# State-space stages: output multiplies and a quarter of the input multiplies on GpSimd, first columns of the decays kept at zero

### What does this kernel compute?

```python
# for each sequence, position t, inner channel e, state n
dA[t, e, n] = exp(delta[t, e] * A[e, n])
u[t, e, n] = dx[t, e] * Bm[t, n]
h[t, e, n] = dA[t, e, n] * h[t - 1, e, n] + u[t, e, n]      # h[-1] = 0
y[t, e] = sum over n of h[t, e, n] * Cm[t, n]
```

### What was edited?

VectorE no longer multiplies the states by C: ScalarE copies the spread row of C from PSUM to SBUF (into the LOG buffer, which is free in these stages), and GpSimd multiplies the states by it. For every fourth state (n % 4 == 3) ScalarE also copies the row of B and GpSimd makes the input. The first column of each sequence in the two decay buffers is set to zero once, Exp writes only the columns behind it, and the reset of each state is gone. TensorE spreads the rows of state n + 2 before it waits for the products of state n. The scan signals its own end. In the steps of both layers the calls are adapted to that.

```diff
--- before.py
+++ after.py
@@ -1571,9 +1571,11 @@
         spare = [k.XN[:, i * CHH * GT:(i + 1) * CHH * GT, :].rearrange("p (i t) d -> p i (t d)", i=CHH) for i in range(4)]
         self.u, self.hc = spare[0:2], spare[2:4]
         self.h = [s.sb(f"h{i}", [P, CHH, GROUP]) for i in range(2)]
-        self.zeros = s.sb("zeros", [P, CHH, BPG])
+        self.c_rows = [flat(k.LOG[:])[:, i * GROUP:(i + 1) * GROUP] for i in range(2)]
+        self.b_rows, self.pool_u_ready, self.b_ready = flat(k.LOG[:])[:, 2 * GROUP:3 * GROUP], s.sem("pool_u_ready"), s.sem("b_ready")
         self.split_ready, self.y_ready = s.sem("split_ready"), s.sem("y_ready")
-        self.spread_ready, self.da_ready, self.reset = s.sem("spread_ready"), s.sem("da_ready"), s.sem("reset")
+        self.spread_ready, self.da_ready, self.h_ready, self.c_ready = s.sem("spread_ready"), s.sem("da_ready"), s.sem("h_ready"), s.sem("c_ready")
+        self.starts_ready, self.u_ready = s.sem("starts_ready"), s.sem("u_ready")
         self.hc_ready, self.added_up = s.sem("hc_ready"), s.sem("added_up")
 
     def pe_spread(self, pe, g, par, n):
@@ -1587,11 +1589,14 @@
 
     def pe_state(self, pe, g, par, n, first, last_group):
 
-        pe.wait_ge(self.hc_ready, g * NST + (n + 1))
+
+        pe.wait_ge(self.u_ready, g * (NST - 4) + (n + 1 - (n + 1) // 4))
+        pe.wait_ge(self.c_ready, g * NST + (n + 1))
         if n + 2 < NST:
             self.pe_spread(pe, g, par, n + 2)
         elif not last_group:
             self.pe_spread(pe, g + 1, 1 - par, n + 2 - NST)
+        pe.wait_ge(self.hc_ready, g * NST + (n + 1))
         if n == 0 and not first:
             pe.wait_ge(self.y_ready, g)
         for i in range(CHH):
@@ -1599,17 +1604,44 @@
         last.then_inc(self.added_up, 1)
 
     def act_state(self, act, g, par, n, first):
+
+        if n >= 2 or not first:
+            act.wait_ge(self.h_ready, g * NST + (n - 1))
+        for i in range(CHH):
+            last = self.nc.scalar.activation(self.da[n % 2][:, i, :, 1:], self.delta[par][:, i, :].rearrange("p (b t) -> p b t", b=BPG)[:, :, 1:],
+                                             ACT.Exp, scale=self.a[:, i * NST + n:i * NST + n + 1])
+        last.then_inc(self.da_ready, 1)
+        act.wait_ge(self.spread_ready, g * NST + (n + 1))
+        if n % 4 == 3:
+            if n > 3 or not first:
+                act.wait_ge(self.pool_u_ready, g * 4 + n // 4)
+            self.nc.scalar.copy(self.b_rows, self.spread[:, 2 * (n % 2), :]).then_inc(self.b_ready, 1)
         if n >= 2 or not first:
             act.wait_ge(self.hc_ready, g * NST + (n - 1))
-        for i in range(CHH):
-            last = self.nc.scalar.activation(self.da[n % 2][:, i, :, :].rearrange("p b t -> p (b t)"), self.delta[par][:, i, :], ACT.Exp,
-                                             scale=self.a[:, i * NST + n:i * NST + n + 1])
-        last.then_inc(self.da_ready, 1)
-
-    def pool_state(self, pool, g, n):
-        pool.wait_ge(self.da_ready, g * NST + (n + 1))
-        starts = self.da[n % 2][:, :, :, 0]
-        self.nc.gpsimd.tensor_tensor(starts, starts, self.zeros[:], ALU.mult).then_inc(self.reset, 1)
+        self.nc.scalar.copy(self.c_rows[n % 2], self.spread[:, 2 * (n % 2) + 1, :]).then_inc(self.c_ready, 1)
+
+    def pool_starts(self):
+        for i in range(2):
+            last = self.nc.gpsimd.memset(self.da[i][:, :, :, 0:1], 0.0)
+        last.then_inc(self.starts_ready, 1)
+
+    def pool_input(self, pool, g, par, n):
+
+        pool.wait_ge(self.b_ready, g * 4 + (n // 4 + 1))
+        pool.wait_ge(self.h_ready, g * NST + (n - 1))
+        b = self.b_rows.rearrange("p (a t) -> p a t", a=1).to_broadcast([P, CHH, GROUP])
+        self.nc.gpsimd.tensor_tensor(self.u[n % 2], self.dx[par][:], b, ALU.mult).then_inc(self.pool_u_ready, 1)
+
+    def pool_state(self, pool, g, par, n, first):
+        if n % 4 == 2:
+            self.pool_input(pool, g, par, n + 1)
+
+        if n >= 2 or not first:
+            pool.wait_ge(self.added_up, g * NST + (n - 1))
+        pool.wait_ge(self.c_ready, g * NST + (n + 1))
+        pool.wait_ge(self.h_ready, g * NST + (n + 1))
+        c = self.c_rows[n % 2].rearrange("p (a t) -> p a t", a=1).to_broadcast([P, CHH, GROUP])
+        self.nc.gpsimd.tensor_tensor(self.hc[n % 2], self.h[n % 2][:], c, ALU.mult).then_inc(self.hc_ready, 1)
 
     def pool_split(self, pool, par, part):
 
@@ -1627,24 +1659,21 @@
     def dve_input(self, dve, g, par, n):
 
         dve.wait_ge(self.spread_ready, g * NST + (n + 1))
-        self.nc.vector.tensor_tensor(self.u[n % 2], self.dx[par][:], self.over_halves(n, 0), ALU.mult)
-
-    def over_halves(self, n, i):
-        return self.spread[:, 2 * (n % 2) + i, :].rearrange("p (a t) -> p a t", a=1).to_broadcast([P, CHH, GROUP])
+        b = self.spread[:, 2 * (n % 2), :].rearrange("p (a t) -> p a t", a=1).to_broadcast([P, CHH, GROUP])
+        self.nc.vector.tensor_tensor(self.u[n % 2], self.dx[par][:], b, ALU.mult).then_inc(self.u_ready, 1)
 
     def dve_state(self, dve, g, par, n, first):
 
-        nc = self.nc
         dve.drain()
-        dve.wait_ge(self.reset, g * NST + (n + 1))
-        nc.vector.tensor_tensor_scan(self.h[n % 2][:].rearrange("p i t -> p (i t)"), self.da[n % 2][:].rearrange("p i b t -> p (i b t)"),
-                                     self.u[n % 2].rearrange("p i t -> p (i t)"), 0.0, ALU.mult, ALU.add)
-        if n + 1 < NST:
+        if n % 4 == 3:
+            dve.wait_ge(self.pool_u_ready, g * 4 + (n // 4 + 1))
+        dve.wait_ge(self.da_ready, g * NST + (n + 1))
+        if n >= 2 or not first:
+            dve.wait_ge(self.hc_ready, g * NST + (n - 1))
+        self.nc.vector.tensor_tensor_scan(self.h[n % 2][:].rearrange("p i t -> p (i t)"), self.da[n % 2][:].rearrange("p i b t -> p (i b t)"),
+                                          self.u[n % 2].rearrange("p i t -> p (i t)"), 0.0, ALU.mult, ALU.add).then_inc(self.h_ready, 1)
+        if n + 1 < NST and n % 4 != 2:
             self.dve_input(dve, g, par, n + 1)
-        dve.drain()
-        if n >= 2 or not first:
-            dve.wait_ge(self.added_up, g * NST + (n - 1))
-        nc.vector.tensor_tensor(self.hc[n % 2], self.h[n % 2][:], self.over_halves(n, 1), ALU.mult).then_inc(self.hc_ready, 1)
 
 
 def over_pairs(engine, count, step):
...
@@ both layers, GpSimd @@
-            nc.gpsimd.memset(scan.zeros[:], 0.0)
+            scan.pool_starts()
...
-                    scan.pool_state(pool, g, n)
+                    scan.pool_state(pool, g, par, n, first)
@@ both layers, VectorE, ahead of the first group @@
+            dve.wait_ge(scan.starts_ready, 1)
```

### What does the profiler show before the change?

The page is one execution under the profiler, slowest core; times in us unless marked ns, Lnnn a source line. Parts: engine busy times, 40 slices in busy tenths (PEclk is TensorE's granted clock), DMA queues, the critical chain, the costliest instruction groups (busy, mean ns, idle before and its releaser), DMA issues. The chain is left out here.

```text
span 6814.4 us, 75627 instructions
## 1 busy us (share of the span) xinstructions
PE 4064.4 (60%) x21844; PEld 2496.9 (37%) x21844; DVE 4152.4 (61%) x7364; ACT 2209.6 (32%) x3858; POOL 1328.9 (20%) x1425
## 2 busy tenths in 40 slices
PE   5755647566654488544666653688735647555474
PEld 4555447222223233231222212344423436534364
DVE  3334643799984577536888885555556635555454
ACT  2322223333321377313333323233232224333242
POOL 0033043122212355330111110000000040200402
PEclk8777668678776699776776775799855769877698
DMA  2012012000001222021000000000000011100111
GB/s 75 1 56 61 0 42 72 16 0 0 0 3 52 75 87 72 11 62 41 0 0 0 0 0 2 16 0 0 0 2 2 0 34 36 44 8 1 41 37 48
DMA packets 224785, 170.31 MB, mean 25 GB/s; under 512 B 27371, under 2 KB 211538, under 8 KB 223650
## 3 DMA queue, kind: packets, MB, share of 16 engines
q1 hardware_dynamic: 204066, 125.44, 6.3%
q0 software_dynamic: 20480, 41.98, 2.1%
HBM read 92.02 MB, written 74.45 MB: 24 GB/s over the span
## 5 line engine op out<-in xcount | busy, mean ns | idle before, releaser
L1598 PE MATMUL s_l_attn_a_y_ps<-XN,c_ident 128*128 128x512 f32 x1024 | 691.0, 813 | 28.6 <-DVE s_l_attn_a_y L1854 12.2
L1640 DVE TENSOR_TENSOR_SCAN s_l_attn_a_h<-s_l_attn_a_da,XN 128x1024 f32<-128x1024 f32 x256 | 588.1, 2297 | 115.3 <-POOL s_l_attn_a_da L1612 95.6
L1605 ACT ACTIVATE s_l_attn_a_da<-s_l_attn_a_delta,s_l_attn_a_a 128x512 f32<-128x512 f32 x512 | 338.7, 713 | 691.6 <-DVE XN L1647 655.9
L613 PE MATMUL s_l_ffn_ffn_down<-down,s_l_ffn_ffn_hid 128*128 x2944 | 425.8, 285 | 206.5 <-DVE s_l_ffn_ffn_hid L485 184.2
L1584 PE MATMUL s_l_attn_a_spread<-s_l_attn_a_parts,s_l_attn_a_pick 96*128 96x512 bf16 x512 | 198.1, 478 | 575.5 <-DVE XN L1647 559.9
L559 POOL DMA_INDIRECT s_l_ffn_ffn_back<-slots_y,s_l_ffn_ffn_slots x320 | 302.9, 947 | 910.1 <-DMA slots_y<-PICK 616.0
L1612 POOL TENSOR_TENSOR s_l_attn_a_da<-s_l_attn_a_da,s_l_attn_a_zeros 128x4 f32<-128x4 f32 x256 | 218.5, 854 | 1317.1 <-ACT s_l_attn_a_da L1605 1146.6
L613 PEld LDWEIGHTS s_l_ffn_ffn_down<-down,s_l_ffn_ffn_hid 128*128 128x128 f32 x2944 | 362.9, 192 | 255.6 <-issue 254.1
L472 DVE COPY s_l_ffn_ffn_xt<-s_l_ffn_ffn_turned 128x128 f32<-128x128 f32 x416 | 121.1, 291 | 548.6 <-PE s_l_ffn_ffn_turned L594 547.0
L605 PE MATMUL s_l_ffn_ffn_up<-s_l_ffn_ffn_xt,s_l_ffn_ffn_own_w 128*128 128x128 f32 x2944 | 411.3, 282 | 7.0 <-DVE s_l_ffn_ffn_own_w L405 4.7
L551 POOL DMA_INDIRECT slots_x<-XN,s_l_ffn_ffn_slots x320 | 313.9, 981 | 386.4 <-DVE s_l_ffn_ffn_slots L449 290.6
(11 more groups left out here) (627 smaller groups left out, 8783.8 us busy)
## 6 DMA issues: line engine op xcount, KB each, us to landing
XNT<-slots_x SPq DMA_DIRECT2D x32, 640.0 KB, 6.1
slots_y<-LOG SPq DMA_DIRECT2D x16, 640.0 KB, 4.3
slots_y<-PICK SPq DMA_DIRECT2D x16, 640.0 KB, 4.3
s_l_attn_b_qr<-s_l_attn_b_q_rows SPq DMA_DIRECT2D x64, 144.0 KB
s_l_attn_b_kr<-s_l_attn_b_k_rows SPq DMA_DIRECT2D x64, 144.0 KB
XNT<-slots_x SPq DMA_DIRECT2D x8, 768.0 KB, 6.2
slots_x<-XN,s_l_ffn_ffn_slots POOLq DMA_INDIRECT x320, 2.2
s_l_ffn_ffn_back<-slots_y,s_l_ffn_ffn_slots POOLq DMA_INDIRECT x320, 2.5
```

The source lines that it names most:

```text
L613: last = nc.tensor.matmul(down[j % 2][:], hid[j % 3][:, c, :], w2[:, bass.ds(first + c * D, D)], start=(c == 0), stop=(c == chunks - 1))
L1598: last = self.nc.tensor.matmul(self.y_ps[:, i, :], self.k.ident[:], self.hc[n % 2][:, i, :], start=(n == 0), stop=(n == NST - 1))
L1605: last = self.nc.scalar.activation(self.da[n % 2][:, i, :, :].rearrange("p b t -> p (b t)"), self.delta[par][:, i, :], ACT.Exp, scale=self ...
L1640: nc.vector.tensor_tensor_scan(self.h[n % 2][:].rearrange("p i t -> p (i t)"), self.da[n % 2][:].rearrange("p i b t -> p (i b t)"), self.u ...
```

### What were the times without the change?

| what | value |
| --- | --- |
| median of three runs | 6828.02 us (6815.45 to 6829.86) |
| the profiled execution | 6816.55 us, span 6814.4 us |
| VectorE busy | 4152.4 us (61%) |
| TensorE busy | 4064.4 us (60%) |
| ScalarE busy | 2209.6 us (32%) |
| GpSimd busy | 1328.9 us (20%) |
| L1640 scan, both stages | x256, 588.1 us busy, mean 2297 ns |
| L1647 states x C on VectorE | x256, 312.7 us busy, mean 1222 ns |
| L1630 input x B on VectorE | x256, 306.4 us busy, mean 1197 ns |
| L1612 reset of the first columns on GpSimd | x256, 218.5 us busy, mean 854 ns |
| L1605 Exp on ScalarE | x512, 338.7 us busy, mean 713 ns |
| L1598 add-up on TensorE | x1024, 691.0 us busy, mean 813 ns |
| L1584 spread on TensorE | x512, 198.1 us busy, mean 478 ns |
| L1624 GpSimd 32x512 tensor by tensor | x32, 49.3 us busy, mean 1541 ns, 1.15 us where no scan ran beside it |

### Faster or slower?

The edit cost 2.3% of the run time.

The kernel became slower: 6979.76 us, median of 8 runs (6968.71 to 6986.08), against 6822.31 us before, measured beside them; ratio 1.0228, 95% interval 1.0216 to 1.0239. That is 157 us more where 64 us less was forecast.

A forecast was written before the change was run, and what follows sets the result against it. VectorE bound both stages before; then alternating scan and GpSimd multiply give 78 us a group against 77 us. With 7 us slipped work, 2 us shorter waits and 4 us given back: net 4 us, 16 groups, -64 us: 6765 us, range 6570 to 6930.

The forecast's parts named there:

- Scan and GpSimd's multiply alternate: In both state-space stages, a scan reading two SBUF tensors and GpSimd's multiply take turns: 2.29 + 2.0 + 0.1 us a state.
- The multiply takes 2.0 us and a state 4.4 us: GpSimd's multiply over 1024 columns, estimated from 1.07 us for 512 and 0.73 us for 256; state 2.29 + 2.0 + 0.1 us.
- Each input on GpSimd adds its own 2.0 us: The four input multiplies moved to GpSimd in each group were counted as 4 x 2.0 us on top of 16 states.
- About 7 us of VectorE's other work slips under each group's multiplies, waits shrink by 2 us, and 4 us are given back: Per group: VectorE, free some 0.8 us of each multiply, gains 7 us, waits 2 us; splits and two-input operations cost 4 us.
- Waits ahead of the scans shrink by 2 us a group: In the state-space stages, the scans' waits for decays become shorter, about 2 us a group.
- GpSimd's splits cost a part of 4 us a group: GpSimd's split and VectorE's two-input operations together give back some 4 us of each group's gain.
- The prediction's own way to the slower side: Multiply of 2.5 us, all on the alternating chain: 20 x 0.5 us a group, +160 us, about 6920 us; slower 0.30.
- the overlap: VectorE's other work slipping under GpSimd's multiplies, about 7 us a group, as VectorE is free some 0.8 us of each.

### Why was the prediction wrong?

The forecast was 6765 us, 64 us less than before; measured were 6979.76 us against 6822.31 us, ratio 1.0228 (1.0216 to 1.0239).

**The main cause.** A scan on VectorE and a multiply on GpSimd exclude each other (what they take turns at is called the port below), so moving the output multiply off VectorE took next to nothing off the path: a plain state, in which VectorE does nothing for another group, costs 2.29 + 2.4 us, 4.68 us instead of 4.79 us. With GpSimd writing a constant in place of the states times C, for the same 2.3 us, a plain state took 3.56 us and the scan beside it 2.29 us. On this full path the change then put four input multiplies a group. With these back on VectorE and the output multiplies left on GpSimd the kernel took 6807.0 us, so the 64 inputs on GpSimd cost 173 us, more than the whole loss. The input multiplies alone on GpSimd, with the outputs on VectorE, cost only 30 us over the kernel before without its resets of the first columns (6847.2 against 6816.9 us).

Step by step:

- *Scan and GpSimd's multiply alternate.* Right, and it held in both directions. It was read from a reset of four columns that lasted 0.93 us instead of 0.20 and ended with the scan. The Trainium skill, SBUF — State Buffer, in "SBUF: two separate sides", calls it an exclusive lock, taken by whichever starts first, and names a VectorE operation with two SBUF inputs against a GpSimd operation that reads SBUF; the trace agrees on both conditions: scans last up to 4.48 us against the multiply and 2.29 us against the fills, and VectorE's multiply with one operand in PSUM takes 1.19 us beside GpSimd's.
- *The multiply takes 2.0 us and a state 4.4 us.* Too small. It takes 2.33 to 2.41 us; a line through 0.73 us for 256 columns and 1.07 us for 512 did not carry to 1024 columns in two blocks. The state took 4.68 us: 256 x 0.28 = 72 us. The Trainium skill, GPSIMD Engine Reference, section 4.1 "Engine selection", puts two-input operations at about twice VectorE's time; here it was 2.33 against 1.22 us, 1.9 times.
- *Each input on GpSimd adds its own 2.0 us.* Too small: 173 us / 64 = 2.7 us; 2.3 us each in the first layer (75.1 us in all) and 3.1 us in the second (99.1 us). GpSimd works its queue in order: the input for the next state comes ahead of the output multiply of the present one, and in the timelines shown both lie between two scans. With idle multiplies of the same size in their place, on which nothing depended, the cost was 92 us (1.4 us each). The other 81 us came with the dependency on the product, 69 us of them in the second layer. There ScalarE's copy of the row of B for state 7 of a group ended 4.2 us after the scan of state 6, and the state took 11.02 us, against 5.97 us with the idle multiply. With the inputs filled with a constant instead the kernel still took 6936.5 us, but that run does not divide the cost further: a GpSimd multiply of 128x4 ahead of the fills stood behind VectorE's work itself (2.20 us instead of 0.20). How the 81 us divide among the late copy, the wait and the order stays open; an input queued one state earlier was not tried.
- *About 7 us of VectorE's other work slips under each group's multiplies, waits shrink by 2 us, and 4 us are given back.* This is the step that failed most: the 7 us were worth 112 us, and the three terms together 80 us, 40 in each layer. With the outputs alone on GpSimd the first layer gained 20 us over the kernel without resets (704.8 against 724.7 us), of which 128 x 0.12 = 15 us are those of the plain states, so some 5 us came instead of 40. VectorE is free of its multiplies there, but much of its other work needs the port too and waited: in that kernel three of its operations (the first product of the convolution, dx and delta) took 52.3 us in the first layer instead of 25.6 us before. The kernel after shows the same three there (mean before: 481, 1225 and 1219 ns):

```profile
L1853 DVE TENSOR_SCALAR s_l_attn_a_conv<-s_l_attn_a_padded,s_l_attn_a_L1a_conv 128x512 f32<-128x512 f32 x14 | 35.4, 2567 | 0.0
...
L1874 DVE TENSOR_TENSOR s_l_attn_a_dx<-s_l_attn_a_delta,s_l_attn_a_xc 128x1024 f32<-128x1024 f32 x8 | 22.6, 2821 | 0.7
L1871 DVE SCALAR_TENSOR_TENSOR s_l_attn_a_delta<-s_l_attn_a_raw,s_l_attn_a_soft 128x1024 f32<-128x1024 f32 x8 | 22.5, 2817 | 3.5 <-ACT s_l_attn_a_soft L1819 3.5
```

- *Waits ahead of the scans shrink by 2 us a group.* They did not. Without the reset alone the kernel gained 10 us; in the kernel after the waits for Exp were 129.3 us, where the waits for the reset had been 95.6 us.
- *GpSimd's splits cost a part of 4 us a group.* Too small in the second layer. GpSimd splits the rows of B and C for the next group between its last states, and the prediction counted their time, but not that the next group waits for them. In the second layer these splits now stand behind the output multiplies, and TensorE can't spread the first rows until the last one is done. The timeline of the kernel after, over the change from one group to the next:

```profile
3332.87 4.41 DVE L1673 TENSOR_TENSOR_SCAN s_l_attn_a_h<-s_l_attn_a_da,XN 128x1024 f32<-128x1024 f32 x1 [4.26 <-POOL XN L1633]
3335.28 2.40 POOL L1651 CAST s_l_attn_a_parts<-s_l_attn_a_rest 32x512 bf16<-32x512 f32 x1
...
3339.20 2.34 POOL L1644 TENSOR_TENSOR XN<-s_l_attn_a_h,LOG 128x1024 f32<-128x1024 f32 x1 [0.23 <-issue]
3341.68 0.60 POOL L1651 CAST s_l_attn_a_parts<-s_l_attn_a_rest 32x512 bf16<-32x512 f32 x1
3342.43 1.01 PE L1586 MATMUL s_l_attn_a_spread<-s_l_attn_a_parts,s_l_attn_a_pick 96*128 96x512 bf16 x2 [13.93 <-POOL s_l_attn_a_parts L1651]
...
3343.48 1.22 DVE L1663 TENSOR_TENSOR XN<-s_l_attn_a_dx,s_l_attn_a_spread 128x1024 f32<-128x1024 f32 x1 [6.20 <-PE s_l_attn_a_spread L1586]
```

VectorE stands still for 6.20 us. The first state of a group in this layer took 9.94 us instead of 5.48, and 12.42 us with the outputs alone on GpSimd. In that kernel the first states of the groups cost 49 us more than in the kernel without resets, and all other states of the layer together 46 us less, so the late splits ate the gain there (908.9 against 907.3 us). It was read from traces and not tried by itself.

The terms add up: without the four inputs the prediction amounts to 6765 - 128 = 6637 us, and 6807 us were measured, 170 us more. Of these 72 us are the size of the multiply. 80 us are the overlap and shorter waits, less what was to be given back (112 + 32 - 64): in the first layer nearly nothing of them came, in the second what came went into the late splits. 12 us are rounding in the prediction's sum, whose terms give 3.2 us a group and not 4 (16 x 4.79 = 76.6 us against 16 x 4.4 + 8 = 78.4 us), and 6 us are left over. The inputs added 173 instead of 128 us, 45 us more. Together these are the 215 us between 6765 and 6980 us.

The prediction's own way to the slower side, a multiply of 2.5 us and about 6920 us, had the multiply nearly right (2.4 us). It still fell 60 us short, as it kept the overlap and the inputs at the multiply's own time.

### What carries over to other kernels?

Before moving an elementwise operation from VectorE to GpSimd, list what VectorE will do meanwhile: if that is a scan or another operation with two SBUF inputs, the two times add up. The move then gains only as much as VectorE's work between two scans, the moved multiply included, was longer than GpSimd's multiply: here 1.22 + 1.20 us against 2.4 us. The useful partner for GpSimd is VectorE's work with an operand in PSUM; once that gap was full here, each further multiply on GpSimd cost 2.7 us in the mean and delayed what was queued behind it, the splits for the next group included. A small operation that reads SBUF is no cheap way around: it too stands behind the scan.

### What did the runs show of the hardware that was not expected?

- A VectorE operation that waits for the port is recorded as busy: the 128x1024 scan counts 2.29 us free, 3.4 us in a plain state behind a multiply, and up to 4.48 us. Busy time alone hid 175 us of waiting in the scans; the end of the GpSimd operation beside it shows it. It is the same on GpSimd: a multiply of 128x4 took 0.20 us alone and up to 2.21 us where a scan or another operation of VectorE held it up.
- A GpSimd fill of 128x1024 f32 took 0.95 us (1.07 us from start to start) and a 2.29 us scan beside it was not lengthened; GpSimd's multiply of that size took 2.33 to 2.41 us.
- A VectorE multiply of one SBUF tensor by a value for each partition, 128x512, took 481 ns before and 2567 ns in the mean beside GpSimd's multiplies, though it has only one tensor input. An operation of that size which adds a value for each partition and reads PSUM took 744 ns before and 742 ns after, GpSimd's multiplies beside it included. The fast form is the one that waits; the Trainium skill, SBUF — State Buffer, in "SBUF: two separate sides", names a 2-port mode of VectorE beside two SBUF inputs as what takes the shared pair, and this row agrees with that.
